# A graph network on one core: engine orders of the first edge loop, its first gathers issued in the node pass, and zeros written in longer runs

## The edit

In the first edge loop ScalarE's turn begins with `evacuate`, and TensorE's `project` stands ahead of `back`. The gathers of the first four chunks and the loads of the first two chunks' features are issued at the end of the node pass, into tiles that this pass doesn't use, and the wait for the node pass' last stores moves into the edge loop, to the engines that reuse those tiles. A piece of zeros is 128 x 4 runs of 4000 B instead of 128 x 8 of 2000 B, from another tile; 14 pieces (one in three chunks) are written in the scan and 11 (one in four) in the backward loop, instead of 12 (one in four) and 13 (one in three). In the second edge loop the residual is added by one multiplication over four tiles instead of four, and the column that links the running maxima of two chunks is copied in one chunk of four.

```diff
-        CLEAR_SCAN, CLEAR_ALL = 12, 25
+        CLEAR_SCAN, CLEAR_ALL = 14, 25
+        blank = xp[0][:, :, :].rearrange("p t f -> p (t f)")[:, 1024:2024]
...
-            to = mean_d.rearrange("n f -> (n f)").rearrange("(p q e) -> p q e", p=128, e=500)
-            act.dma_start(to[:, 8 * i:8 * i + 8, :],
-                          blank.unsqueeze(1).to_broadcast([128, 8, 500])).then_inc(cleared, 16)
+            to = mean_d.rearrange("n f -> (n f)").rearrange("(p q e) -> p q e", p=128, e=1000)
+            act.dma_start(to[:, 4 * i:4 * i + 4, :],
+                          blank.unsqueeze(1).to_broadcast([128, 4, 1000])).then_inc(cleared, 16)
...
                 def blanks(c, k):
-                    if c % 4 == 0 and c // 4 < CLEAR_SCAN:
+                    if c % 3 == 0 and c // 3 < CLEAR_SCAN:
                         act.wait_ge(clear, 1)
-                        clear_means(act, c // 4)
+                        clear_means(act, c // 3)
...
                 def blanks(c, k):
-                    if c % 3 == 0 and CLEAR_SCAN + c // 3 < CLEAR_ALL:
-                        clear_means(act, CLEAR_SCAN + c // 3)
+                    if c % 4 == 0 and CLEAR_SCAN + c // 4 < CLEAR_ALL:
+                        clear_means(act, CLEAR_SCAN + c // 4)
...
+        HX, HF = 6, 4
+        hs = [b[:, 0:CE] for b in buf[12:14] + spare[16:18]]
+
+        def all_stored(eng, slots):
+
+            for k in slots:
+                eng.wait_ge(g_store[k], 16 * ((HALVES + SLOTS - 1 - k) // SLOTS))
+
+        def load_features(eng, c):
+            eng.dma_start(hs[c % HF], whole(hs_d, c)).then_inc(h_hs[c % HF], 16)
+
+        def gather_means(pool, c):
+            for t in range(TE):
+                col = c * TE + t
+                nc.gpsimd.indirect_dma_start(mean_rows[c % HF][:, t, :], None, mean_d[:, :],
+                                             bass.IndirectOffsetOnAxis(ap=srci[:, col:col + 1], axis=0)
+                                             ).then_inc(h_ag[c % HF], 16)
...
                 pipelined(sp, HALVES, [(0, load), (2, load_next_means), (5, keep)])
-                for k in range(SLOTS):
-                    sp.wait_ge(g_store[k], 16 * ((HALVES + SLOTS - 1 - k) // SLOTS))
+                for c in range(2):
+                    load_features(sp, c)
...
                 for k in range(4):
                     pool.wait_ge(m_scat[k], 16 * TE * in_slot(k))
+                for c in range(HF):
+                    gather_means(pool, c)
...
             @block.gpsimd
             def _(pool):
                 release(earlier)
-                for c in range(ECH):
+                for c in range(HF, ECH):
                     after(pool, h_atr, c, HF)
...
+                    gather_means(pool, c)
...
             @block.sync
             def _(sp):
+                all_stored(sp, range(2, SLOTS))
+
                 def load_rows(c, k):
...
-                def load_features(c, k):
-                    after(act, h_y, c, HF)
-                    act.dma_start(hs[c % HF], whole(hs_d, c)).then_inc(h_hs[c % HF], 16)
-                for c in range(3):
-                    load_features(c, c)
-                pipelined(act, ECH, [(2, elu_source), (2, elu_target), (10, keep_queries), (5, logs), (8, evacuate),
+                def load_next(c, k):
+                    if c + 3 < ECH:
+                        after(act, h_y, c + 3, HF)
+                        load_features(act, c + 3)
+                load_features(act, 2)
+                pipelined(act, ECH, [(8, evacuate), (2, elu_source), (2, elu_target), (10, keep_queries), (5, logs), 
                                      (6, normalize_source), (5, roots), (0, mean),
-                                     (0, lambda c, k: load_features(c + 3, k), ECH - 3), (9, put)])
+                                     (0, load_next), (9, put)])
...
-                pipelined(pe, ECH, [(3, transpose), (0, mean_back), (7, back), (1, project), (8, queries)])
+                pipelined(pe, ECH, [(3, transpose), (0, mean_back), (1, project), (7, back), (8, queries)])
...
+                    if c == 0:
+                        all_stored(dve, range(2))
-                    nc.vector.tensor_tensor(mean_rows[k], xd[c % HX], bom[0:TP, :].unsqueeze(1).to_broadcast([TP, TE, 128]),
+                    nc.vector.tensor_tensor(ob[k], xd[c % HX], bom[0:TP, :].unsqueeze(1).to_broadcast([TP, TE, 128]),
...
+                    nc.tensor.matmul(pO[c % 2][0:TP, :].rearrange("p (t f) -> p t f", t=TE), ident[0:TP, 0:TP], x1[k],
+                                     start=True, stop=False)
                     for t in range(TE):
-                        into = pO[c % 2][0:TP, t * 128:(t + 1) * 128]
-                        nc.tensor.matmul(into, aa[k][:, t * TP:(t + 1) * TP], woT[:, :], start=True, stop=False)
-                        last = nc.tensor.matmul(into, ident[0:TP, 0:TP], x1[k][:, t, :], start=False, stop=True)
+                        last = nc.tensor.matmul(pO[c % 2][0:TP, t * 128:(t + 1) * 128], aa[k][:, t * TP:(t + 1) * TP],
+                                                woT[:, :], start=False, stop=t == TE - 1)
...
-                    nc.vector.tensor_copy(mx[k][:, 0:1], mx[(k - 1) % 4][:, CE:CE + 1])
+                    if k == 0 and c > 0:
+                        nc.vector.tensor_copy(mx[0][:, 0:1], mx[3][:, CE:CE + 1])
```

More of the change, by code:

```diff
@@ L211, in program @@
         CO, TA, NTA, INV, TCV, ZE, ON = range(7)
-        blank = bufs[:, 13 * 512 + 12:13 * 512 + 512]
         row = store[0:1, PAD + 256 * 20:PAD + 256 * 20 + 512]
@@ L662, in program @@
         tb = [b[:, 0:CE] for b in spare[12:16]]
-        stay = [b[0:1, 0:CE // 2].bitcast(bf16) for b in spare[8:12]]
+        stay = [b[0:1, q:q + CE // 2].bitcast(bf16) for b in spare[8:10] for q in (0, CE // 2)]
         hT, aT, ts = ([b[:, 0:CE] for b in buf[q:q + n]] for q, n in ((0, 2), (2, 4), (6, 2)))
@@ L1012, in _ @@
                 nc.tensor.matmul(bank[2][:, 0:128], ones[:, :], dS, start=True, stop=True).then_inc(f_p, 1)
-        g_store = [sem(f"g_store{k}") for k in range(SLOTS)]
+        g_store = [nc.alloc_semaphore(name=f"g_store{k}") for k in range(SLOTS)]
+        HX, HF = 6, 4
+        h_hs, h_ag = ([nc.alloc_semaphore(name=f"h_{n}{k}") for k in range(HF)] for n in ("hs", "ag"))
+        hs = [b[:, 0:CE] for b in buf[12:14] + spare[16:18]]
[10 more added lines that the diff above has]
+                                             ).then_inc(h_ag[c % HF], 16)
         g_norm, g_relu, g_tr, g_ht, g_y, g_exp, g_cut, g_elu, g_back, g_sum = (
@@ L1150, in program @@
         earlier = len(held)
-        HX, HF = 6, 4
         h_xd, h_xs = ([sem(f"h_{n}{k}") for k in range(HX)] for n in ("xd", "xs"))
         h_keep, h_ob = [sem(f"h_keep{k}") for k in range(4)], sem("h_ob")
-        h_hs, h_ag = ([sem(f"h_{n}{k}") for k in range(HF)] for n in ("hs", "ag"))
         h_qst = [sem(f"h_qst{k}") for k in range(2)]
@@ L1176, in program @@
         with nc.Block() as block:
-            ag, xs, xd = ([tiles(b) for b in q] for q in (spare[0:4], spare[4:10], spare[10:16]))
-            hs = [b[:, 0:CE] for b in spare[16:20]]
+            ag = mean_rows
+            ob, xs, xd = ([tiles(b) for b in q] for q in (spare[0:4], spare[4:10], spare[10:16]))
             nd, ns = ([tiles(b) for b in q] for q in (spare[20:22], spare[22:24]))
-            aT, xes, zs, xed, zd, hT, qo = ([b[:, 0:CE] for b in buf[q:q + 2]] for q in range(0, 14, 2))
+            aT, xes, zs, xed, zd, hT = ([b[:, 0:CE] for b in buf[q:q + 2]] for q in range(0, 12, 2))
+            qo = [b[:, 0:CE] for b in spare[18:20]]
             pA, pX, pZ, pT, pK, pQ = (bank[i] for i in (0, 3, 4, 5, 6, 7))
@@ L1207, in keep_rows @@
                     after(sp, h_ob, c)
-                    move_edges(sp, edge_rows(x1_d, c), mean_rows[k], h_keep[k])
+                    move_edges(sp, edge_rows(x1_d, c), ob[k], h_keep[k])
                 pipelined(sp, ECH, [(5, keep_rows), (0, load_rows)])
@@ L1386, in program @@
             qs, oo, ee = ([b[:, 0:CE] for b in q] for q in (spare[0:4], spare[4:8], spare[8:12]))
-            mx = [b[:, 0:CE + 1] for b in spare[16:20]]
+            ring = hn[0][:, :, :].rearrange("p t f -> p (t f)")
+            mx = [ring[:, k * CE:k * CE + CE + 1] for k in range(4)]
             dd = [b[:, 0:CE] for b in spare[20:24]]
@@ L1473, in _ @@
             def _(dve):
-                nc.vector.memset(mx[3], 0.0)
+                nc.vector.memset(mx[0][:, 0:1], 0.0)
                 nc.vector.memset(ll[1], 0.0)
@@ L1490, in maximum @@
                     after(dve, i_max, c, 1)
-                    nc.vector.tensor_copy(mx[k][:, 0:1], mx[(k - 1) % 4][:, CE:CE + 1])
+                    if k == 0 and c > 0:
+                        nc.vector.tensor_copy(mx[0][:, 0:1], mx[3][:, CE:CE + 1])
                     nc.vector.tensor_tensor_scan(mx[k][:, 1:CE + 1], nb[c % 2], pS[c % 2][:, 0:CE],
```

(2 more changed lines are left out.)

## What the kernel has to compute

```python
h = relu(layernorm(x))
# layer 1: message on each edge, mean at its target, then a node update
m   = elu(batchnorm(concat(h[src], edge_attr) @ W1 + b1))
agg = segment_sum(m, dst) / max(count, 1)          # 0 at nodes without an edge
x   = x + elu(batchnorm(concat(h, agg) @ W2 + b2))
h   = relu(layernorm(x))
# layer 2: attention of 8 heads over the edges into each target
q, k, v = h @ Wq.T + bq, h @ Wk.T + bk, h @ Wv.T + bv
a   = segment_softmax(sum(q[dst] * k[src]) / sqrt(16), dst)
x   = x + (segment_sum(a * v[src], dst) @ Wo.T + bo)
```

## Baseline

| | |
|---|---|
| median of 3 runs | 2099.81 us (2085.03 to 2100.77) |
| profiled execution, its time and its span | 2086.41 us, 2084.7 us |
| busy over the span | DVE 85%, PE 74%, ACT 72%, POOL 62% |
| gathers of the first edge loop (L1194) | issued from 1256.9 to 1614.5 us |
| scatters of the second edge loop (L1171) | issued from 1726.1 to 2078.4 us |
| moved by DMA | 450.10 MB, mean 216 GB/s |

### Its profile

How to read it: one execution, slowest core, us unless ns; L and a number is a source line. 1 busy time by engine, 2 the same in 40 slices (tenths; PEclk the granted TensorE clock), 3 DMA queues, 4 the chain that set the end, 5 groups by cost and what they waited for, 6 DMA issues and landing times. The chain is left out here.

```text
span 2084.7 us, 31013 instructions
## 1 busy us (share of the span) xinstructions
PE 1536.9 (74%) x7718; PEld 993.5 (48%) x7718; DVE 1771.9 (85%) x5369; ACT 1490.7 (72%) x3215; POOL 1283.2 (62%) x1010
## 2 busy tenths in 40 slices
PE   2888888732889896899999964666666677777772
PEld 2777777500556564555555542444444324443432
DVE  6999999698767684999999973788888969999993
ACT  2999999774545465999999963788888845554551
POOL 3766666387888713755555617876666007888887
PEclk9999999955899998999999986999999979999996
DMA  5999999498999955999999956777777433344331
GB/s 163 295 292 287 286 292 287 140 309 252 302 303 309 294 158 154 304 300 306 298 312 306 304 177 147 182 204 193 199 199 196 134 100 101 102 104 109 102 94 41
DMA packets 325714, 450.10 MB, mean 216 GB/s; under 512 B 83614, under 2 KB 247980, under 8 KB 319266
## 3 DMA queue, kind: packets, MB, share of 16 engines
q1 hardware_dynamic: 175952, 295.78, 46.7%
q10 hardware_dynamic: 69586, 90.21, 14.5%
q0 software_dynamic: 80000, 62.14, 12.4%
HBM read 244.71 MB, written 205.20 MB: 216 GB/s over the span
## 5 line engine op out<-in xcount | busy, mean ns | idle before, releaser
L1171 POOL DMA_INDIRECT out_rows<-gram,scai x200 | 290.9, 1455 | 173.0 <-ACT gram L1437 111.3
L434 POOL DMA_INDIRECT mean_d<-gram,scai x200 | 242.1, 1210 | 230.5 <-issue 123.7
L1194 POOL DMA_INDIRECT xa<-mean_d,srci x200 | 246.0, 1230 | 159.7 <-issue 98.9
L408 POOL DMA_INDIRECT bufs<-in_x,srci x200 | 242.2, 1211 | 138.0 <-issue 83.4
L1134 PE MATMUL bank<-bufs,w2s 128*128 128x512 f32 x392 | 215.7, 632 | 34.3 <-DVE bufs L1080 34.0
L614 PE MATMUL bank<-hn 128*128 128x129 f32 x1568 | 192.3, 281 | 55.2 <-ACT hn L579 52.4
L614 PEld LDWEIGHTS bank<-hn 128*128 128x128 f32 x1568 | 182.9, 195 | 66.7 <-ACT hn L579 63.7
L676 POOL DMA_INDIRECT xa<-in_x,dsti x104 | 135.1, 1299 | 60.0 <-issue 31.1
L1141 PEld LDWEIGHTS bank<-ident,bufs 128*128 128x128 f32 x784 | 97.7, 141 | 104.5 <-issue 101.8
L676 POOL DMA_INDIRECT hn<-in_x,dsti x96 | 125.2, 1304 | 34.3 <-issue 33.7
L1080 DVE SCALAR_TENSOR_TENSOR bufs<-bank,bn,bufs 128x512 f32<-128x512 f32 x196 | 144.4, 737 | 0.1
(11 more groups left out here) (257 smaller groups left out, 4560.2 us busy)
## 6 DMA issues: line engine op xcount, KB each, us to landing
mean_d<-bufs ACTq DMA_DIRECT2D x25, 2000.0 KB
xa<-in_x SPq DMA_DIRECT2D x25, 1024.0 KB, 7.0
xa<-in_x SPq DMA_DIRECT2D x50, 512.0 KB, 6.3
xp<-in_x SPq DMA_DIRECT2D x24, 1024.0 KB, 6.9
xp<-in_x SPq DMA_DIRECT2D x48, 512.0 KB, 6.3
out_rows<-xa SPq DMA_DIRECT2D x48, 512.0 KB
out_rows<-xp SPq DMA_DIRECT2D x48, 512.0 KB
hs_d<-bufs SPq DMA_DIRECT2D x50, 250.0 KB, 7.0
```

Of the source, the lines that this page charges most:

```text
L408: nc.gpsimd.indirect_dma_start(dest[k][:, t, :], None, table[:, :], bass.IndirectOffsetOnAxis(ap=index[:, col:col + 1], axis=0)).then_inc( ...
L434: nc.gpsimd.indirect_dma_start(mean_d[:, :], bass.IndirectOffsetOnAxis(ap=scai[:, col:col + 1], axis=0), mean_rows[c % 4][:, t, :], None, ...
L1171: nc.gpsimd.indirect_dma_start(out[:, :], bass.IndirectOffsetOnAxis(ap=scai[:, col:col + 1], axis=0), rows[k][:, t, :], None, bounds_check ...
L1194: nc.gpsimd.indirect_dma_start(ag[c % HF][:, t, :], None, mean_d[:, :], bass.IndirectOffsetOnAxis(ap=srci[:, col:col + 1], axis=0)).then_i ...
```

## Measured

Run time went down by 4.4%.

The changed kernel takes 2006.15 us (median of 4 runs, 1998.06 to 2018.34) against 2100.29 us (4 runs, 2085.03 to 2106.72): the ratio is 0.9561, with a 95% interval of 0.9492 to 0.9631. The profiled executions lie at opposite ends of these ranges: 2086.41 us before, 2018.34 us after, so their traces differ by 68 us only. The last column of the table says why.

The account below looks back on a forecast made before the run. No engine was full; a ring over ScalarE and TensorE held the first edge loop. Terms 50 + 22 + 6 + 3 = 81 us off 2099.8 gave about 2018, stated as 2014 us, 8 in 10 between 1988 and 2045.

Parts of the forecast that it names:

- The ring over ScalarE and TensorE: First edge loop: new engine orders end ScalarE's 1.25 us wait for the projection; about 1.0 us x 50 = 50 us off.
- The bounds that come next: First edge loop: step falls toward ScalarE's own 6.6 us; 6.85 us taken, since VectorE and the means' path are near.
- The start of the loop: Between node pass and first edge loop: early gathers and later waits for stores take 22 us off the 32 us.
- The zeros: Backward loop: two 2 MB pieces moved to the scan, 13 us of DMA, PE close behind; 6 us off.
- The second edge loop: VectorE, full there, is spared the 166 ns copy, less its overlap, in 37 of 50 chunks; 3 us off.
- The feared way to the other side: Scan's zeros outrun the DMA, mark loads come late, edge loop enters another ring at nearly 7.9 us; then 2105 us.

## Review

### Why the prediction was right, and where a term was mis-sized

The kernel became 4.4% faster (ratio 0.9561, some 92 us of 2100), and 2014 us was forecast for 2006 us measured. That the two lie so close is partly luck: one term came out three times too small, two too large, and a difference of 23 us in the second edge loop, which was not foreseen, is there in some profiles and not in others. The main cause is the new order of the engines in the first edge loop. With both orders put back in the changed kernel, that loop took 412.3 us instead of 365.5, its step 7.84 us instead of 6.76, and the whole kernel lost 42 us; with the two orders alone in the kernel before, the loop fell from 414.5 to 360.0 us.

- *The ring over ScalarE and TensorE: right.* The load of the next features in ScalarE's queue waited for the projection, this stood behind the transposes, and these waited for ScalarE's evacuation late in its turn. The forecast was 1.0 us in each of 50 steps; measured were 1.1 us (7.87 to 6.76) and 46.8 to 54.5 us in the loop. One detail differs: one half was enough. With TensorE's order alone put back the step stayed at 6.75 us, so the evacuation at the head of ScalarE's turn opens the ring without the other half. The bounds that come next were foreseen rightly, ScalarE near 6.6 us and VectorE close to it. Where the step is shortest, 6.51 us (with short runs of zeros, for one), ScalarE is busy 200.00 us of 200; where it is 6.76 us, VectorE is busy 197.8 of 200, and in each step two of its small instructions, lengthened while a gather is issued, hold the next one off for 0.65 us instead of 0.27. GpSimd's gathers fill the step too, at either length, but TensorE never waits for them.
- *The start of the loop: right, too large.* 22 us were forecast for gathers issued in the node pass and for the later wait for its stores. The first transposes did come 20.4 us sooner after the node pass (12.1 instead of 32.4 us). But the loads of the first features, now the next thing waited for, held the first projection 7.3 us, and VectorE came to work only 15.9 us sooner (28.2 us of idleness instead of 44.1). No run took this part out alone; but with only the two orders changed VectorE's pause, from its last addition's start to its next, was 43.2 us, and in all six kernels that have the part it was 28.5 to 29.5 (before, 44.8). How much the gathers give and how much the stores isn't separated.
- *The zeros: right in sign, mis-sized by a factor of three.* 6 us were forecast for two pieces of 2 MB moved from the backward loop to the scan, from 4 MB at some 310 GB/s (13 us) with TensorE close behind; the stretch from the backward loop to the node pass fell by 18.9 us (296.2 to 277.3), and by up to 26 in other kernels with the same places. The step that failed was to price a piece by the DMA's bytes alone. It also costs ScalarE time: its stores of the means sit in the same queue, and with 13 pieces in that loop one of 26 KB took 5.66 us to issue behind a piece instead of 0.85. VectorE, which waits for ScalarE's deviations there, waited 15.2 us less (57.0 to 41.8), most of the 18.9. Fewer pieces in that loop, one in four chunks instead of one in three, are what helps: with long runs and the old places the stretch took 303.3 us; with short runs and the new places it took 278.2 us. What part of it is the shared queue and what part the DMA's load isn't shown, since no run sent the zeros from another queue. What long runs do is let the scan carry 14 pieces: 366 GB/s instead of 321, and 103.4 us of scan instead of 108.0.
- *The second edge loop: 2 us where they were sought, none in the end.* 3 us were forecast from the copy that goes in three chunks of four (38 of 50). From VectorE's last scan of the first chunk to that of the last it takes 345.8 us with the old code and 343.6 with the new one, 2.2 us less, where the loop is short. But the first of them comes 2.2 us later after the loop's start (18.9 against 16.7 us). TensorE's granted clock was 0.50 from 8.4 to 12.4 us after that start in the changed kernel with the old orders, where it was 1.00 from 7.8 to 11.8 us in the kernel before; whether the change makes this isn't shown. In all the loop takes 400.5 us before and 400.3 to 400.4 with the new code.
- *The feared way to the other side:* the small loads of the scan's marks (they say which edges continue a target's sum) come late behind the zeros, and the first edge loop falls into another ring at 7.9 us. Neither came: the step of that loop was 6.76 us or less in every kernel with the evacuation at the head of ScalarE's turn. The scan grew by 4.6 us only with short runs in the new places, and there TensorE waited for the marks no longer than in the kernel before (35.0 us in both); ScalarE's issues of zeros took up to 8.0 us each instead of 0.37.

What was not foreseen is larger than the small terms: the second loop has two lengths, 400 and 420 to 424 us, by how GpSimd's scatters fall on VectorE's scans in time. The profiled execution of before has the short one and that of the changed kernel the long one, which is why their spans differ by 68 us while the medians differ by 94. Terms from the two traces: 53.5 us in the first edge loop from VectorE's first work on (402.1 to 348.6), 15.9 between the passes, 18.9 at the zeros, 3.6 within the node pass, less 0.7 before the backward loop and 23.2 in the second loop, make 68.0. The 3.6 us aren't the change's: the kernel with the orders alone, whose node pass is the old one, is 4.5 us shorter there. What decides the length of the second loop isn't known. It isn't the code of that loop, which showed both lengths in its old form and in its new one; but three kernels profiled on one chip all had the short one, and three on another all the long one.

### What to carry to other kernels

When no engine is full and all wait a little, follow one wait around: a ring over two queues is opened by moving the step that the other engine waits for to the head of its queue, and one such move may be enough. Here the loop fell by 46.8 to 54.5 us, and one half of the change did it. Before a big background write is priced by its bytes, look at whose queue it sits in and what that engine issues behind it. And an engine that never stands still need not be the bound: GpSimd's gathers filled the step of the first loop, and nobody waited for them. Look for who waits for its work. In the second loop ScalarE did, 69.5 us in all, and there the scatters cost 23 us.

### What the runs showed of the hardware that was not expected

**VectorE lengthens GpSimd's indirect transfers, and the phase can lock.** A scatter alone takes 1.19 us to issue. In the changed kernel, with the long second loop (step 7.09 us, three scatters), one that began 0.37 us ahead of two scans of VectorE took 3.77 us, near 1.19 + 1.25 + 1.23 = 3.67; where the loop is short the lengthened ones take 1.50 and 1.95 us, and four fit. The Trainium skill says in "SBUF — State Buffer", section "Who interferes with whom", that a VectorE instruction with two inputs in SBUF contends with a GpSimd instruction that reads SBUF, and that the order of issue decides who is blocked. Both scans here have two such inputs, and the trace agrees that the two engines contend. The order it shows is another: the scatter began first by its record and was the one lengthened, and the scans took 1.25 and 1.23 us. VectorE pays elsewhere: in the first edge loop two of its small instructions took 0.61 and 0.53 us during a gather's issue instead of 0.17 and 0.16. Gathers in the first edge loop are lengthened too: 1.56, 1.56, 1.21 and 1.21 us at a step of 6.76 us, 1.67 and three of 1.21 us at a step of 6.51 us, which other runs had; with four gaps of 0.30 us each sum is the step. The second form, from the kernel with short runs:

```profile
1479.78 1.21 POOL L1033 DMA_INDIRECT gram<-mean_d,srci  x1 [0.30 <-issue]
...
1481.29 1.67 POOL L1033 DMA_INDIRECT gram<-mean_d,srci  x1 [0.30 <-issue]
...
1486.29 1.21 POOL L1033 DMA_INDIRECT gram<-mean_d,srci  x1 [0.30 <-issue]
```

**Runs of 4000 B move faster than runs of 2000 B.** With the same 14 pieces in the scan, the DMA moved 321 GB/s at a busy share of 1.04 with short runs and 366 GB/s at 1.01 with long ones, 14% more. With 12 pieces it was 311 GB/s at 1.06 and 323 GB/s at 0.90. The Trainium skill explains slow small descriptors, in "DMA: Bandwidth & Descriptors", section "Why small descriptors are slow (HBM only)", by a fixed overhead of about 3 cycles in each beside one cycle for every 32 B. An estimate from this overhead of that page would be 2% between these two sizes; the measurement decides, and it is larger here. In the backward loop, with the same 13 pieces, the longer runs moved no more (303 GB/s from 520 to 600 us before, 304 with long runs), but at a busy share of 0.95 instead of 1.04; the loop did not become shorter by it (303.3 us to the node pass, 296.2 before).

**A DMA issue can hold a computing engine.** The issue of a 26 KB store by ScalarE took 0.85 us once the zeros were written and 5.66 us behind 2 MB of zeros, and the engine's own work stopped with it for 4.58 us. In the scan with 14 pieces in short runs the issue of a piece of zeros itself took up to 8.0 us, where it took 0.37 us with long runs.
